# A selective scan: sums of states by accumulated float32 turns, and four states' drives by products with diagonal matrices

## What was changed

The sum of the states is now kept turned, with tokens on the partitions: each state is added by eight 128x128 products with `is_transpose` that accumulate into PSUM, where before two float32 products of 512 columns with the identity did it. The skip term D * x is no longer added by VectorE: TensorE starts the sum with products of x and diagonal matrices of D, which GpSimd makes once. z is stored and loaded with tokens on the partitions; VectorE multiplies the turned sum by it in place, TensorE turns the result back and ScalarE copies it for the output product. The drives of four states (2, 6, 10, 13) come from TensorE: products of the turned du with 128x128 diagonal matrices that hold B. DMA makes these matrices in DRAM: it writes zeros in the front stage, and then for each batch the diagonal, one element of 4 bytes at a time; they are loaded once for each batch. VectorE keeps the product of four states, ScalarE that of seven, GpSimd of one. Decay, scan and product with C now work in place in a ring of five tiles, and the sum runs two states behind instead of three. The output product has its half steps at every state from the eighth on, instead of two in three from the sixth on.

```diff
     return w_in, w_x, w_dt, taps, cbias, w_in_loads, loads
 
 
-SCAN_POOL, SCAN_ACT = (4, 12), (1, 3, 5, 7, 9, 11, 13, 15)
-SCAN_DVE = [s for s in range(NST) if s not in SCAN_POOL and s not in SCAN_ACT]
+SCAN_POOL, SCAN_ACT, SCAN_DIAG = (14,), (1, 3, 5, 7, 9, 11, 15), (2, 6, 10, 13)
+SCAN_DVE = [s for s in range(NST) if s not in SCAN_POOL and s not in SCAN_ACT and s not in SCAN_DIAG]
+
+
+def diagonals_from(dram, i, b):
+
+    at = dram["diag"][i, :].rearrange("(p j) -> p j", j=SEQ + 1)[:, 0:SEQ].rearrange("p (t x) -> p t x", x=P)[:, :, 0:1]
+    s = SCAN_DIAG[i]
+    return at, dram["bc"][s:s + 1, b * SEQ:(b + 1) * SEQ].rearrange("o (t p) -> p t o", p=P)
 
 
 class FirstGroup:
...
         xpad = n.sb("xpad", [P, MT, NTAP - 1 + SEQ])
         conv = n.sb("conv", [P, MT, CH])
         xc = n.sb("xc", [P, XS, MT, CH])
-        zs = n.sb("zs", [P, 2, MT, CH])
+        zs = n.sb("zs", [P, 2, TC, DI])
         xd = n.sb("xd", [XD + 1, 2, CH])
         bc_rest = n.sb("bc_rest", [NBC, CH])
         bc_mid = n.sb("bc_mid", [NBC, CH], BF16)
...
             for c in range(4, NCH):
                 load_x(c)
             scan_loads.start(sp)
+            for i in range(len(SCAN_DIAG)):
+                sp.dma_start(dram["diag"][i, 0:P * SEQ].rearrange("(p a c) -> p a c", p=P, c=DM),
+                             g["c_zeros"][:, None, :].to_broadcast([P, SEQ // DM, DM])).then_inc(diag_zero, 16)
 
             def chunk_of(name, c):
                 h = c % HB
                 return dram[name][c // HB, :, :, h * CH:(h + 1) * CH].rearrange("m p t -> p m t")
 
             for q in STEPS:
+                if q == HB + 2:
+                    sp.wait_ge(diag_zero, 16 * len(SCAN_DIAG))
+                    for c in range(HB):
+                        sp.wait_ge(out_bc[c], 16)
+                    for i in range(len(SCAN_DIAG)):
+                        sp.dma_start(*diagonals_from(dram, i, 0)).then_inc(diag_set, 16)
                 if q == NCH:
                     sp.wait_ge(out_dt, 16 * HB)
                     sp.dma_start(early.dt[:, :], dram["dt"][0, 0, :, :]).then_inc(early.dt_in, 16)
...
                     sp.wait_ge(silu_x, MT * (q + 1))
                     sp.dma_start(chunk_of("x", q), xc[:, q % XS, :, :]).then_inc(out_x[q % XS], 16)
                     sp.wait_ge(z_done, MT * (q + 1))
-                    sp.dma_start(chunk_of("z", q), zs[:, q % 2, :, :]).then_inc(out_z[q % 2], 16)
+                    sp.dma_start(dram["z"][q * CH:(q + 1) * CH, :].rearrange("(t p) d -> p t d", p=P),
+                                 zs[:, q % 2, :, :]).then_inc(out_z[q % 2], 16)
             for s in range(XS):
                 sp.wait_ge(out_x[s], 16 * (NCH // XS))
             for s in range(2):
                 sp.wait_ge(out_z[s], 16 * (NCH // 2))
                 sp.wait_ge(out_bc[s], 16 * (NCH // 2))
+            sp.wait_ge(diag_set, 16 * len(SCAN_DIAG))
             sp.wait_ge(out_dt, 16 * (NCH + 1))
             sp.wait_ge(out_du, 16 * (NCH + 1))
 
...
                 if kind == "x" and m == 0:
                     pe.wait_ge(t_act, q + 1)
                     pe.wait_ge(t_dve, q + 1)
-                col = m if kind == "x" else MT + m
                 for k in range(KC):
-                    mm = pe.matmul(PS[:, bank_of(kind, q, m), :], w_in[:, k, col * P:(col + 1) * P],
-                                   xnT[:, q % 2, k, :], start=k == 0, stop=k == KC - 1)
+                    own, moved = w_in[:, k, m * P:(m + 1) * P], xnT[:, q % 2, k, :]
+                    if kind == "z":
+                        own, moved = xnT[:, q % 2, k, m * P:(m + 1) * P], w_in[:, k, DI:2 * DI]
+                    mm = pe.matmul(PS[:, bank_of(kind, q, m), :], own, moved, start=k == 0, stop=k == KC - 1)
                 mm.then_inc(in_psum, 1)
 
             def x_proj(c):
...
         PS, X, ident = g["PS"], g["X"], g["ident"]
         _, a_neg, d_par, w_out, _ = weights
         POOL_S, ACT_S = SCAN_POOL, SCAN_ACT
-        NP, NA = len(POOL_S), len(ACT_S)
-        NV = NST - NP - NA
-        NHC, NH = 4, 3
+        NP, NA, NG = len(POOL_S), len(ACT_S), len(SCAN_DIAG)
+        NV = NST - NP - NA - NG
+        RING = 5
         BY_DVE = SCAN_DVE
         pick, turn, bT, duT = early.pick, early.turn, early.bT, early.duT
         dt, du = (early.dt, n.sb("dt1", [P, SEQ])), (early.du, n.sb("du1", [P, SEQ]))
-        xc, zs = n.sb("xc", [P, SEQ]), n.sb("zs", [P, SEQ])
+        xc, zs = n.sb("xc", [P, SEQ]), n.sb("zs", [P, TPB, P])
+        d_diag = n.sb("d_diag", [P, MT, P])
         c_all = n.sb("c_all", [P, NST, SEQ])
         b_all = n.sb("b_all", [P, NP, SEQ])
-        dA, h = n.sb("dA", [P, 2, SEQ]), n.sb("h", [P, NH, SEQ])
+        ring = n.sb("ring", [P, RING, SEQ])
         dBu = n.sb("dBu", [P, SEQ])
-        hC = n.sb("hC", [P, NHC, SEQ])
+        diag = n.sb("diag", [P, NG, TPB, P])
         yz = n.sb("yz", [P, MT, SEQ])
         scaled = n.sb("scaled", [P, TPB, P])
 
         dt_in = [early.dt_in, n.sem("dt_in1")]
-        xz_in = n.sem("xz_in")
+        x_in, z_in, d_made, x_used = n.sem("x_in"), n.sem("z_in"), n.sem("d_made"), n.sem("x_used")
         b_psum = n.sem("b_psum")
         c_in = [n.sem(f"c_in{i}") for i in range(NST)]
         b_in = [n.sem(f"b_in{i}") for i in range(NP)]
-        dA_done, scanned, hC_done, summed = (n.sem(x) for x in ("dA_done", "scanned", "hC_done", "summed"))
+        decayed, scanned, weighed, summed = (n.sem(x) for x in ("decayed", "scanned", "weighed", "summed"))
+        diag_in = [n.sem(f"diag_in{i}") for i in range(NG)]
+        diag_set, diag_bu = n.sem("diag_set"), n.sem("diag_bu")
         dve_bu, pool_bu, act_bu = n.sem("dve_bu"), n.sem("pool_bu"), n.sem("act_bu")
         bT_psum, bT_made = early.bT_psum, early.bT_made
         duT_psum, duT_made, scaled_made = early.duT_psum, early.duT_made, n.sem("scaled_made")
-        y_read, yz_done = n.sem("y_read"), n.sem("yz_done")
+        gated, back_psum, yz_done = n.sem("gated"), n.sem("back_psum"), n.sem("yz_done")
         out_psum, out_added, zeroed = n.sem("out_psum"), n.sem("out_added"), n.sem("zeroed")
         YB, OB, TB = 4, 6, 7
-        LAG = 3
+        LAG = 2
         HALVES = SEQ // BANK
         FIN = LAG
-        OUT0 = 5
+        OUT0 = 7
         TURN = 13
+        BACK, LATE_BACK = 4, 9
         gate_w, gate_bias = n.sb("gate_w", [P, KC, GW]), n.sb("gate_bias", [P, 1])
         rows_of_tile = Rows()
         CHAIN = 9
...
         def pair_of(s):
 
             return PS[:, (s % 2) * HALVES:(s % 2 + 1) * HALVES, :].rearrange("p a n -> p (a n)")
+
+        def back_half(m, s):
+
+            first = LATE_BACK if m == 1 else BACK
+            return s - first if first <= s < first + HALVES else None
 
         @block.sync
         def _(sp):
...
                 if not last:
                     load_dt(*((b + 1, 0) if m == MT - 1 else (b, m + 1)), first)
                 if not first:
-                    sp.wait_ge(yz_done, b * MT + m)
-                sp.dma_start(xc[:, :], dram["x"][b, m, :, :]).then_inc(xz_in, 16)
-                sp.dma_start(zs[:, :], dram["z"][b, m, :, :]).then_inc(xz_in, 16)
+                    sp.wait_ge(back_psum, HALVES * (b * MT + m))
+                sp.dma_start(zs[:, :, :], dram["z"][b * SEQ:(b + 1) * SEQ, m * P:(m + 1) * P].rearrange("(t p) d -> p t d", p=P)
+                             ).then_inc(z_in, 16)
+                if not last:
+                    nb, nm = (b + 1, 0) if m == MT - 1 else (b, m + 1)
+                    sp.wait_ge(x_used, b * MT + m + 1)
+                    sp.dma_start(xc[:, :], dram["x"][nb, nm, :, :]).then_inc(x_in, 16)
                 if m == MT - 1 and not last:
                     for s in range(NST):
-                        sp.wait_ge(hC_done, unit(b, m, s) + 1)
+                        sp.wait_ge(weighed, unit(b, m, s) + 1)
                         load_c(b + 1, s)
                         if by_pool(s) is not None:
                             sp.wait_ge(pool_bu, NP * (b * MT + m) + by_pool(s) + 1)
                             load_b(b + 1, by_pool(s))
-
-            load_b(0, 0)
+                        if by_diag(s) is not None:
+                            sp.wait_ge(diag_set, 16 * NG * (b + 1))
+                            sp.wait_ge(diag_bu, NG * (b * MT + m) + by_diag(s) + 1)
+                            load_diag(b + 1, by_diag(s))
+
             for s in range(NST):
+                if s + 1 in SCAN_DIAG:
+                    load_diag(0, by_diag(s + 1))
+                if s == 1:
+                    sp.dma_start(xc[:, :], dram["x"][0, 0, :, :]).then_inc(x_in, 16)
                 load_c(0, s)
-                if s in POOL_S[:-1]:
-                    load_b(0, by_pool(s) + 1)
+                if s == 3:
+                    load_b(0, 0)
             for b in range(BATCH):
                 for m in range(MT):
                     group(b, m, b == 0 and m == 0, b == BATCH - 1 and m == MT - 1, False)
...
```

(178 more changed lines are left out.)

## The computation

```python
xz = hidden_states @ in_proj_w
x, z = jnp.split(xz, 2, axis=-1)
x = silu(conv(x) + conv_b)
dt_low, Bm, Cm = jnp.split(x @ x_proj_w, [DT_RANK, DT_RANK + D_STATE], axis=-1)
dt = softplus(dt_low @ dt_proj_w + dt_bias)
A = -jnp.exp(A_log)

def step(h, inp):
    u_t, dt_t, B_t, C_t = inp
    dA = jnp.exp(dt_t[:, :, None] * A)
    dBu = dt_t[:, :, None] * B_t[:, None, :] * u_t[:, :, None]
    h = dA * h + dBu
    y_t = jnp.einsum('bdn,bn->bd', h, C_t)
    return (h, y_t)
_, y = jax.lax.scan(step, h0, xs)
y = jnp.swapaxes(y, 0, 1) + D_param * x
y = y * silu(z)
return y @ out_proj_w
```

## The kernel as it stood

| | us |
|---|---|
| time before, median of 3 runs | 2520.09 (2519.22 to 2523.76) |
| span of the profiled execution | 2519.8 |
| VectorE (DVE) busy, whole span | 1775.4 (70%) |
| TensorE (PE) busy, whole span | 2231.9 (89%) |
| GpSimd (POOL) busy, whole span | 1379.7 (55%) |
| ScalarE (ACT) busy, whole span | 1327.1 (53%) |

### Its profile

How to read it: one execution, slowest core, us unless ns; L and a number is a source line. 1 busy time by engine, 2 the same in 40 slices (tenths; PEclk the granted TensorE clock), 3 DMA queues, 4 the chain that set the end, 5 groups by cost and what they waited for, 6 DMA issues and landing times. The chain is left out here.

```text
span 2519.8 us, 34697 instructions
## 1 busy us (share of the span) xinstructions
PE 2231.9 (89%) x11166; PEld 1307.0 (52%) x11167; DVE 1775.4 (70%) x2696; ACT 1327.1 (53%) x2550; POOL 1379.7 (55%) x1040
## 2 busy tenths in 40 slices
PE   8894888988988989499995699999998569999998
PEld 3342444544544545399993434434444336666666
DVE  7998999999999999655556888989895751111100
ACT  5777887787787786322223536666665211111110
POOL 1545999899899896277765413333333123334332
PEclk9997999999999999699997879999999779999999
DMA  5457346025025022644447623333321603333322
GB/s 167 151 188 252 101 141 200 17 84 200 18 84 201 17 67 68 212 72 71 72 62 161 132 54 80 74 78 69 78 53 57 202 27 83 69 70 71 74 51 26
DMA packets 160819, 248.95 MB, mean 99 GB/s; under 512 B 33233, under 2 KB 105745, under 8 KB 160530
## 3 DMA queue, kind: packets, MB, share of 16 engines
q1 hardware_dynamic: 131394, 208.02, 27.0%
q0 software_dynamic: 29280, 39.11, 9.5%
HBM read 161.08 MB, written 90.57 MB: 100 GB/s over the span
## 5 line engine op out<-in xcount | busy, mean ns | idle before, releaser
L1266 POOL TENSOR_TENSOR scan_hC<-scan_h,scan_c_all 128x1024 f32<-128x1024 f32 x256 | 612.4, 2416 | 65.6 <-DVE scan_h L1121 64.6
L1121 DVE TENSOR_TENSOR_SCAN scan_h<-scan_dA,banks 128x1024 f32<-128x1024 f32 x224 | 504.6, 2275 | 21.9 <-ACT scan_dA L1043 13.3
L896 PE MATMUL banks<-scan_hC,all_ident 128*128 128x512 f32 x1024 | 486.5, 599 | 26.4 <-DVE scan_xc L1128 26.4
L2397 ACT ACTIVATE attn_pt<-banks 128x1024 f32<-128x1024 f32 (+3 forms) x384 | 290.9, 811 | 169.3 <-PE banks L2345 167.4
L1036 ACT ACTIVATE scan_scaled<-mamba_duT,mamba_bT 128x128 f32<-128x128 f32 x1024 | 311.9, 387 | 21.9 <-PE banks L873 21.5
L2288 POOL TENSOR_SCALAR_AFFINE_SELECT attn_pt<-attn_pt 128x256 f32<-128x256 f32 x256 | 102.6, 407 | 330.0 <-ACT attn_pt L2397 326.5
L896 PEld LDWEIGHTS banks<-scan_hC,all_ident 128*128 128x128 f32 x1024 | 185.1, 191 | 179.4 <-issue 129.2
L3133 DVE TENSOR_TENSOR ffn_y<-banks,ffn_gates 128x512 f32<-128x512 f32 x31 | 21.5, 692 | 328.5 <-PE banks L2872 321.7
L3184 POOL DMA_INDIRECT out<-ffn_y,ffn_ids x64 | 105.3, 1645 | 268.5 <-DVE ffn_y L3133 257.3
L2419 DVE TENSOR_REDUCE attn_m_lo<-banks 128x1 f32<-128x512 f32 (+3 forms) x368 | 225.2, 655 | 27.8 <-PE banks L2310 21.9
L2310 PE MATMUL banks<-attn_K,attn_Q 96*128 96x512 bf16 (+3 forms) x768 | 233.1, 341 | 6.6 <-DVE attn_mask L2409 6.0
(11 more groups left out here) (350 smaller groups left out, 3830.1 us busy)
## 6 DMA issues: line engine op xcount, KB each, us to landing
scan_c_all<-scratch_bc SPq DMA_DIRECT2D x64, 512.0 KB, 5.5
ffn_w<-in_e_w SPq DMA_DIRECT2D x16, 1024.0 KB, 5.3
attn_Q<-scratch_q SPq DMA_DIRECT2D x96, 128.0 KB, 4.0
scratch_x<-front_xc SPq DMA_DIRECT2D x8, 1024.0 KB, 5.7
scratch_z<-front_zs SPq DMA_DIRECT2D x8, 1024.0 KB, 7.6
scan_xc<-scratch_x SPq DMA_DIRECT2D x16, 512.0 KB, 3.7
scan_zs<-scratch_z SPq DMA_DIRECT2D x16, 512.0 KB, 4.6
scratch_o<-attn_ot SPq DMA_DIRECT2D x16, 512.0 KB
```

The lines of the kernel that those rows point to most:

```text
L896: mm = pe.matmul(PS[:, YB + i, :], ident[:, :], hC[:, u % NHC, i * BANK:(i + 1) * BANK], start=s == 0, stop=s == NST - 1, skip_group_check ...
L1121: dve.tensor_tensor_scan(h[:, u % NH, :], decay, drive, 0.0, ALU.mult, ALU.add).then_inc(scanned, 1)
L1266: pool.tensor_tensor(hC[:, u % NHC, :], h[:, u % NH, :], c_all[:, s, :], ALU.mult).then_inc(hC_done, 1)
L2397: act.activation(pt[:, at % 4, 2 * pair:2 * pair + 2, 0:width], PS[:, ST + 2 * pair:ST + 2 * pair + 2, 0:width], ACT.Exp, scale=HD ** -0.5 ...
```

## Measured

The edit hardly moved the run time (+0.43%).

The changed kernel takes 2532.75 us (median of 4 runs, 2529.12 to 2534.43) against 2519.69 before (now the median of 4 runs): a ratio of 1.0043, with a 95% interval of 1.003 to 1.0055. By this ratio it is slower by about 11 us (the two medians are 13.1 apart), where 26 us less was forecast.

What follows compares the result with a forecast made beforehand. VectorE was taken to bound the scan stage: 58 us less work there, minus 18 at the gate, 10 with the output product and 4 for first loads and end, leaves 26, so 2494 us, between 2466 and 2528.

Steps and rivals of the forecast that it cites:

- GpSimd no longer in the way: Scan stage: GpSimd, busy 45.0 of 48 us, gives up one of two drive products and falls further below VectorE.
- the loads: Start of the scan stage: the first group waits on three more loads of 512 KB; 4 us together with the end.
- All scans alike: Scan stage, VectorE: sixteen scans at 2.27 us in each group, with no term for contention.
- Less work on VectorE: Scan stage: VectorE loses two drive products (2 x 1.21) and the skip term (1.26) per group, 58 us over the stage.
- TensorE's pace: Scan stage: turns at 0.138 us each; a diagonal drive of eight two-pass products takes 2.0, just under the scan of 2.27.
- passes at the pace of their weight load: TensorE's diagonal drives: at 0.194 us a pass each takes 3.1, giving about 2545 us; chance of slower 0.19.
- The gate behind the diagonal drive: Third state of each group: the gate waits for a last sum run behind a diagonal drive; 1.2 us each, 18 lost.
- The output product: Six groups carrying it: TensorE has 4 us for each diagonal step; about 2 us lost each, 10 in all.
- the end: End of the scan stage: two more turns and copies; 4 us together with the first group's loads.

## Afterwards

### Why the prediction was wrong

**The main cause.** The kernel became slower, not faster, because a row of B that GpSimd multiplies as the first thing of each group is loaded late: behind four rows of C at the start of the scan, and behind fifteen at each change of batch. Before, GpSimd drove states 4 and 12, and its first row was loaded ahead of all rows of C at the start and behind five of them at a change of batch; now it drives state 14 alone, and the loads follow the order of the states, while GpSimd still makes its product at the start of the group. It stood still for 8.7, 8.4 and 7.8 us at the three changes of batch, and behind it TensorE's sums and broadcasts and then VectorE, whose waits for the broadcast rose from 5.0 to 32.4 us. With this one load moved to the front and nothing else changed, the kernel took 2510.4 us instead of 2532.8: 0.9949 of the time before, where the changed kernel had 1.0043. The row also met a queue that the change had made busier (DMA share 1.02 in the ten us after its issue at one change of batch, where the kernel before had 0.37 in the same ten us); how much of each wait that made up is open, but once the row was first these waits were gone, but for the one at the start of the stage.

**The step that failed.** The prediction said of GpSimd only that it gives up one drive product and so falls further below VectorE, and it put at nothing what GpSimd waits for and what its new operands do beside VectorE. These two left-out terms are the next two points.

**GpSimd no longer in the way: wrong.** The prediction read GpSimd's share of busy time. Its total did fall, by 28 us over the stage. But what GpSimd does first in a group and what that waits for decides when TensorE can add and VectorE go on: 27.4 us. The forecast had given the loads 4 us together with the end of the stage, from their volume. The diff showed the order: four diagonal matrices and fifteen rows of C before the row of B, and the product that reads it at the first state.

**All scans alike: wrong, as a term put at nothing.** The prediction took sixteen scans of 2.27 us in a group and spoke of no contention. Before, the decay of a state that GpSimd drives lay in PSUM and its drive in SBUF, and those 32 scans took 2.27 as well. The change puts decay and drive of state 14 both in SBUF. The sixteen scans of this state then took 2.27 to 4.47 us, 2.99 on average, or GpSimd's product took up to 4.34 instead of 2.36. With the decay put back into PSUM, and that alone, the scans took 2.27 again, GpSimd's longest product 2.42, and the kernel 12 us less. The Trainium skill states on the page "SBUF — State Buffer", section "Who interferes with whom": "A DVE instruction with two SBUF inputs contends with a GpSimd instruction that reads SBUF", and that the order of issue decides which of the two blocks. The traces agree: the longest scan, 4.47, is a little under 2.27 plus the 2.36 of one product, and the 240 scans with one operand in PSUM kept 2.27 beside the same products.

The profile before already showed it, in another place. There VectorE multiplied by silu(z) with both inputs in SBUF, and GpSimd's two products that began beside one of these instructions, at 333.49, took 5.67 us, where two took 4.70 elsewhere. The instruction, and the shortest, median and longest of GpSimd's products in that kernel (ns):

```profile
333.32 1.20 DVE L1138 TENSOR_TENSOR scan_yz<-scan_xc,scan_zs 128x1024 f32<-128x1024 f32 x1
```

```profile
L1266 POOL TENSOR_TENSOR scan_hC<-scan_h,scan_c_all x256: 2337/2363/3351, 236.7 to 982.9; 128x1024 f32<-128x1024 f32 x128
```

The change took this one away, as the gate now reads the sum from PSUM, and brought the other in.

**Less work on VectorE: right.** The prediction took 58 us off VectorE. The drive products fell from 116.1 to 77.3 us of busy time and the skip term's 18.9 went. Together they are 57.7 by the sum of the single instructions, which overlap by about 0.1 us each where they follow without a gap; VectorE's busy time fell by 42.0, and by 53.5 without the lengthening of the scans of state 14.

**TensorE's pace: right.** Turns that accumulate came out at 0.135 us each (276.2 / 2048), where 0.138 was forecast, and the two passes of a diagonal product at 0.255, so eight products take 2.02 us and hide behind a scan of 2.27. VectorE waited for a diagonal drive once, 2.6 us, at the start of the stage. What the prediction named as the way to a slower kernel, passes at the pace of their weight load (0.194 us), did not come true.

**The gate behind the diagonal drive: right in kind, a little large.** The forecast was 18 us, for a last sum that TensorE adds only behind a diagonal drive; the wait before the end pass of a group rose from 2.6 to 16.0, by 13.4. In a kernel that had the row first and the decay back in PSUM, TensorE then added the last state ahead of the diagonal drive: the wait was 0, and the kernel took 2478.1 us instead of 2495.0.

**The output product: too large.** 10 us were forecast for the six groups that carry it (at the 2 us a group named there it would have been 12); VectorE's waits for it rose from 3.2 to 6.3 us. Why so little was lost, no run shows.

**The account.** The terms are those of the two profiled executions. Less work on VectorE gave 53.5 us. Of what had been forecast as lost, the gate and the output product took 16.5 (13.4 and 3.1). Waits before scans took 7.2, which was not forecast and was not varied in any run. That alone would have been a kernel some 30 us faster. The late row took 27.4. The two SBUF operands took 11.5 in the lengths of the scans. The rest of the kernel behind the last scan was 3.8 longer. That makes 12.9 us slower, as the two profiled executions are. The prediction had booked about as much for the end, for two more turns and copies; but with the decay back in PSUM, and turns and copies still there, the stretch from the last scan to the attention part was as short as before (353.0 us with the late row and 352.5 with the row first, against 353.1; the changed kernel took 356.4, and 356.8 with only the row moved). So 3.3 of these 3.8 us go with the two SBUF operands too.

**A number that nearly came true, partly by luck.** With the two left-out costs removed and all else of the change as it was, the kernel took 2495.0 us, where 2494 was forecast for the change itself. The terms inside do not match as well: 4.5 us less came off VectorE than forecast, the forecast losses at the gate and the output product were 11.5 too large, and waits of 7.2 before scans, and of some 2 us more for diagonal drives at the start once the row was first, were not in the sum.

### What to carry to other kernels

When a change gives an engine's extra job to another item of a loop, look at what that engine does first in an iteration and where in the load order its operand now stands: the engine's share of busy time did not show it here. When buffers are merged or work is made in place, write down for each VectorE instruction how many of its inputs then lie in SBUF, if GpSimd reads SBUF beside it. And where one engine's queue holds both a long product for the next item and the last sum of the one before, their order can be worth as much as their length: here 16.9 us for one sum moved ahead.

### What the runs showed of the hardware that was not expected

A VectorE scan of 1024 elements with both operands in SBUF, beside GpSimd's products, took 2.27, 2.49, 3.93 or 4.47 us by the moment at which it began (2.27 with one operand in PSUM); where it took 2.49, GpSimd's four products beside it took 2 us longer.

The diagonals, written by DMA from DRAM to DRAM in 16 transfers of 1024 single elements of 4 bytes each, landed with a median of 8.3 us. Nothing waited for them: the only wait for a diagonal matrix was TensorE's 1.1 us at the first load.
